# State space loop: the causal mask written into the decay banks by ScalarE instead of TensorE

## The diff under test

In the loop the mask matmul is gone. ScalarE copies the mask from SBUF into two PSUM banks with one instruction: banks 6 and 7 (sums 0 and 1) after the fourth tap, once VectorE has weighed the turned x, and banks 4 and 5 (sums 2 and 3) after the squares and the next pair's first tap. The matmuls of a sum are added to what lies there. Sums 2 and 3 now stand behind the projection of tile 1, and no longer ahead of it. Outputs and turned x start a bank with their first matmul only.

```diff
-                            nc.tensor.matmul(to[:, :], p.c16("ident"), p.c16("before_row"), start=True, stop=False)
-                            nc.tensor.matmul(to[:, :], pick(0), cumT[:R, half * 512:(half + 1) * 512], start=False, stop=False)
+                            nc.tensor.matmul(to[:, :], pick(0), cumT[:R, half * 512:(half + 1) * 512], start=False, stop=False, skip_group_check=True)
...
                                 ins = nc.tensor.matmul(y_of(b, head), decays[:, g, q * P:(q + 1) * P],
-                                                       dtx[:, 1 - r, b, head * 64:(head + 1) * 64], start=True, stop=True)
+                                                       dtx[:, 1 - r, b, head * 64:(head + 1) * 64], start=(g % 2 == 0 and q == 0), stop=True,
+                                                       skip_group_check=True)
...
-                            for g in range(4):
-                                if g == 2:
-
-                                    pe.wait_ge(s.square_ready.sem, s.square_ready.at(m + -2))
-                                decay_sums(m + -1, g)
+                            pe.wait_ge(s.row_mask_laid.sem, s.row_mask_laid.at(m + -1))
+                            decay_sums(m + -1, 0)
+                            decay_sums(m + -1, 1)
                         if has_a:
                             project(m, r, 1)
+                        if has_b:
+
+                            pe.wait_ge(s.mask_laid.sem, s.mask_laid.at(m + -1))
+                            decay_sums(m + -1, 2)
+                            decay_sums(m + -1, 3)
...
+                        def lay_mask(first, signal):
+                            nc.scalar.copy(p.psum[:, first * 512:(first + 2) * 512].rearrange("p (k n) -> p k n", k=2),
+                                           p.c16("before_row").rearrange("p (o n) -> p o n", o=1).broadcast_to([P, 2, 512])
+                                           ).then_inc(signal.up(trips), 1)
...
                             silu(m, r, 2)
                             tap(m, r, 4)
+
+                            act.wait_ge(s.dtx_ready.sem, s.dtx_ready.at(m * 2 + 1))
+                            lay_mask(6, s.row_mask_laid)
                             silu(m, r, 3)
...
                             tap(m + 1, 1 - r, 0)
                         if has_a:
+                            if has_b:
+
+                                act.wait_ge(s.square_ready.sem, s.square_ready.at(m + -1))
+                            lay_mask(4, s.mask_laid)
                             silu(m, r, 4)
```

More of the change, by code:

```diff
@@ L299 @@
     "sums_ready", "sums_used", "wq_ready", "wT_psum", "wT_ready", "spread_ready",
-    "masked_ready", "limits_ready", "limitsT_psum", "limitsT_ready", "exponents_ready", "values_spread",
+    "masked_ready", "row_mask_laid", "mask_laid", "limits_ready", "limitsT_psum", "limitsT_ready", "exponents_ready", "values_spread",
     "read_psum", "read_copied", "read_turned", "mask_ready", "seeded", "oT_rest_ready", "onward_ready",
@@ L2133, in decay_sums @@
                             pick = lambda sign: third[:R, sign, bass.ds(pair_m * 2 + head, 1)].broadcast_to([R, P])
-                            nc.tensor.matmul(to[:, :], p.c16("ident"), p.c16("before_row"), start=True, stop=False)
-                            nc.tensor.matmul(to[:, :], pick(0), cumT[:R, half * 512:(half + 1) * 512], start=False, stop=False)
+                            nc.tensor.matmul(to[:, :], pick(0), cumT[:R, half * 512:(half + 1) * 512], start=False, stop=False, skip_group_check=True)
                             for q in range(4):
                                 b = 4 * half + q
-                                ins = nc.tensor.matmul(to[:, q * P:(q + 1) * P], cumT[:R, b * P:(b + 1) * P], pick(1), start=False, stop=(q == 3))
+                                ins = nc.tensor.matmul(to[:, q * P:(q + 1) * P], cumT[:R, b * P:(b + 1) * P], pick(1), start=False, stop=(q == 3),
+                                                       skip_group_check=True)
                             ins.then_inc(s.decay_psum.up(trips), 1)
@@ L2163, in turn_x @@
                             for b in range(4 * half, 4 * half + 4):
-                                ins = nc.tensor.transpose(bank[6 + half][:, b % 4 * P:(b % 4 + 1) * P], xs[:, b * P:(b + 1) * P], p.c("ident"))
+                                ins = nc.tensor.matmul(bank[6 + half][:, b % 4 * P:(b % 4 + 1) * P], xs[:, b * P:(b + 1) * P], p.c("ident"),
+                                                       start=(b % 4 == 0), stop=True, is_transpose=True, skip_group_check=True)
                             ins.then_inc(s.x_turned.up(trips), 1)
```

## The computation

```python
xc, Bc, Cc = silu(causal_conv(x_ssm)), silu(causal_conv(Bm)), silu(causal_conv(Cm))   # 4 taps
decay = exp(dt * A)
dtx = dt[..., None] * xc
h = decay[..., None, None] * h + dtx[..., None] * B_t[:, :, None, :]      # for each token t
y = einsum('bhpn,bhn->bhp', h, C_t)
y = y * rsqrt(mean(y * y, axis=-1) + 1e-6) * silu(z)
return y.reshape(B, T, H * P) @ Wout.T
```

## Where the time went without the edit

| what | value |
|---|---|
| time, median of 3 runs | 1809.48 us |
| profiled execution, its own time | 1811.62 us |
| span of the profile | 1809.8 us |
| mean granted TensorE clock, share of full speed | 0.922 |
| busy in 270 to 335 us (65 us of the loop): TensorE / VectorE / ScalarE / GpSimd | 64.95 / 61.94 / 44.22 / 27.09 us |
| granted clock in 270 to 335 us | 1.00 |
| mask matmuls (L2134), all 64, durations that overlap | 24.4 us |
| output copy of ScalarE (L2255), mean of one, 128 x 1024 | 0.999 us |
| exponential of ScalarE (L2229), mean of one, 128 x 512 | 0.596 us |
| start of the output copy in three steps in a row | 279.83, 304.60, 329.37 us |

### Profiler output for the unedited kernel

How to read it: one execution, slowest core, us unless ns; L and a number is a source line. 1 busy time by engine, 2 the same in 40 slices (tenths; PEclk the granted TensorE clock), 3 DMA queues, 4 the chain that set the end, 5 groups by cost and what they waited for, 6 DMA issues and landing times. The chain is left out here.

```text
span 1809.8 us, 30480 instructions
## 1 busy us (share of the span) xinstructions
PE 1535.3 (85%) x11168; PEld 1117.0 (62%) x11168; DVE 1319.2 (73%) x2278; ACT 861.2 (48%) x1354; POOL 462.1 (26%) x531
## 2 busy tenths in 40 slices
PE   6899999999899998457778769989998768989864
PEld 5678888888797566122366534579986335746631
DVE  3289999999775774689888584557777843668687
ACT  3356777666524363544344412445666322526544
POOL 2233444433243341155305101320000000415200
PEclk9999999999999998778898989999999899999875
DMA  4000000001000000100010002010000320010000
GB/s 158 24 21 29 29 29 29 23 20 29 1 13 11 4 3 8 38 0 0 0 50 5 12 20 119 2 42 8 16 18 30 112 77 33 2 63 2 1 1 24
DMA packets 18294, 49.99 MB, mean 28 GB/s; under 512 B 2050, under 2 KB 8578, under 8 KB 17028
## 3 DMA queue, kind: packets, MB, share of 16 engines
q1 hardware_dynamic: 18180, 48.44, 8.0%
HBM read 47.39 MB, written 1.05 MB: 27 GB/s over the span
## 5 line engine op out<-in xcount | busy, mean ns | idle before, releaser
L2277 DVE SCALAR_TENSOR_TENSOR arena<-psum,arena 128x1016 f32<-128x1016 f32 (+2 forms) x240 | 303.5, 1265 | 35.9 <-ACT arena L2214 30.2
L915 DVE TENSOR_REDUCE limits<-psum 128x4 f32<-128x512 f32 (+2 forms) x256 | 148.0, 620 | 78.8 <-PE psum L770 48.7
L2123 PE MATMUL psum<-ssm_XT_hi,ssm_split 128*128 128x512 f32 x640 | 194.5, 406 | 11.8 <-POOL ssm_split L2082 5.7
L883 ACT ACTIVATE PT<-psum 128x1024 f32<-128x1024 f32 x112 | 108.6, 1021 | 105.7 <-PE psum L801 105.7
L2214 ACT ACTIVATE arena<-psum,arena 128x1024 f32<-128x1024 f32 x80 | 89.2, 1115 | 105.9 <-PE psum L2123 104.6
L2123 PEld LDWEIGHTS psum<-ssm_XT_hi,ssm_split 128*128 128x128 f32 x640 | 116.2, 191 | 37.1 <-POOL ssm_split L2082 11.0
L770 PE MATMUL psum<-K,QR 32*128 32x256 f32 (+1 forms) x320 | 112.7, 421 | 6.1 <-DVE limits L915 5.0
L2081 POOL TENSOR_TENSOR ssm_split<-arena,const 128x256 fp32r<-128x256 f32 x80 | 58.5, 731 | 198.9 <-PE psum L2123 196.0
L2123 PE MATMUL psum<-ssm_XT_lo,ssm_split 128*128 128x512 f32 x320 | 101.0, 397 | 0.0
L427 PE MATMUL psum<-const 128*128 128x512 bf16 x262 | 80.7, 421 | 15.1 <-PEq L610 4.1
L2968 POOL TENSOR_TENSOR fed<-dtx,b_all 128x1024 f32<-128x1024 f32 x16 | 67.3, 4208 | 83.6 <-DVE state L3045 51.6
(11 more groups left out here) (486 smaller groups left out, 3737.5 us busy)
## 6 DMA issues: line engine op xcount, KB each, us to landing
expert_mask<-in_expert_masks SPq DMA_DIRECT2D x32, 256.0 KB, 3.0
arena<-in_ssm_in SPq DMA_DIRECT2D x16, 384.0 KB, 3.1
arena<-in_L_xattn SPq DMA_DIRECT2D x1, 5120.0 KB, 16.0
arena<-in_ssm_in SPq DMA_DIRECT2D x16, 256.0 KB, 3.0
arena<-in_L_ffn SPq DMA_DIRECT2D x1, 2592.0 KB, 9.2
arena<-in_L_xattn SPq DMA_DIRECT2D x2, 1280.0 KB, 9.2
arena<-in_L_ffn SPq DMA_DIRECT2D x1, 2176.0 KB, 9.0
ssm_gated<-in_ssm_z SPq DMA_DIRECT2D x4, 512.0 KB, 5.4
```

The source lines that it names most:

```text
L883: nc.scalar.activation(PT[:, u % 2, 2 * k:2 * k + 2, :, :].rearrange("p r h q -> p (r h q)"), p.psum[:, (2 + 2 * k) * 512:(4 + 2 * k) * 51 ...
L915: ins = nc.vector.tensor_reduce(limits[:, u % 2, r, :, k], score_bank(r)[:, :].rearrange("p (h k) -> p h k", h=4)[:, :, lo:hi], AX.X, ALU. ...
L2123: ins = nc.tensor.matmul(bank[tile_bank(r, tile) + half][:, :], w_part(tile, kw, c), x_part(kx, c, slice(half * 512, (half + 1) * 512)), s ...
L2277: ins = nc.vector.scalar_tensor_tensor(out[:, :, ago:], product[:, :, :P - ago], tap, out[:, :, ago:], ALU.mult, ALU.add)
```

## Timing with the edit

The kernel now needs 0.84% more time.

The changed kernel takes 1824.63 us (median of 5 runs, 1822.55 to 1830.41), the kernel before 1810.28 us beside it (5 runs, 1808.7 to 1812.43). The ratio is 1.0084, with a 95% interval of 1.0068 to 1.0099: slower by 14 to 15 us (14.4 between the medians). The profiled execution took 1824.63 us, its span is 1822.8 us at a mean granted clock of 0.924 (0.922 before).

The account below looks back on a forecast made before the run. TensorE and VectorE were taken as nearly full, with the later exponentials delaying products and first mix in a closed loop: 15 steps x 1.1 us = 16.5 us, 1809.5 + 16.5 = 1826 us, range 1811 to 1836.

Parts of the forecast that it names:

- The delay at each station: ScalarE's chain in the loop: 1.56 us late at the SiLU, 1.24 at the tap, about 1.1 at products and first mix.
- The tap's term: ScalarE, next pair's first tap: 1.56 us of delay less 0.32 of idle time, leaving 1.24.
- 16.5 had been forecast: Whole loop: 15 full steps, each 1.1 us longer, add 16.5 us to 1809.5.
- mostly idle: ScalarE: the saving is paid on an engine said to be mostly idle, but not at this place.
- The price of a copy: ScalarE: each mask copy takes about 1.00 us, like the output copy; back-to-back instructions overlap by about 0.1 each.
- TensorE's saving is spent waiting: TensorE in the loop: about 0.9 us saved a step goes into a wait that recurs each step.
- The way to a faster kernel: Copies fit ScalarE's idle time; 0.9 us saved closes VectorE's gaps: 13 us, about 1797 us; faster by over 0.2%: chance 0.14.

## Looking back

### Why the prediction was right

**The main cause.** The two mask copies lengthen a chain through ScalarE that closes on itself once a step, and that made each step of the loop about 1.0 us longer: 15 steps of 0.97 us on the mean are 14.6 us, of a measured 14.4. In each step VectorE weighs the turned x with dt; ScalarE waits for that, lays the first mask, applies a SiLU, copies and squares the outputs, applies the next pair's first tap, lays the second mask, applies the last SiLU, switches its table and takes the exponentials; only then may TensorE write the products of C and B over the bank that an exponential has read, and VectorE mix them; and VectorE's work behind the mix leads to the next weighting of x. The exponentials came 1.90 us later after the weighted x than before (start to start 319.80 - 311.03 = 8.77 us, against 310.39 - 303.52 = 6.87). About 0.8 us of that fell into the time in which the finished exponential had lain waiting for TensorE (310.94 to 311.80). The rest, 1.13 us at the products, moved the first mix on VectorE, which now idles 0.91 us ahead of it in place of 0.23, and another 0.24 us before the sum of squares. The step grew from 24.77 to 25.77 us. With neither copies nor mask matmuls, in the new order, the kernel took 1807.5 us against 1810.3, so the new order and the start flags cost no more than the missing mask matmuls save. With the copies kept, and only the SiLU put ahead of the first of them, so that it fills ScalarE's wait, the step was 0.64 us shorter than in the changed kernel and the kernel took 1816.6 us, with 1811.4 for the kernel before beside it.

**The delay at each station.** The forecast was a delay of 1.56 us at the SiLU behind the first copy, 1.24 at the next tap, 1.9 at the exponentials, 1.1 at the products. Measured from the start of the weighting of x, before and after: 1.55 (0.12 to 1.67), 1.11 (3.33 to 4.44), 1.90, and 1.13 (8.28 to 9.41). The tap's term was too large by the overlap of neighbours, which had been taken off only at the end. For the same reason the second copy added 0.79 us between the tap and the exponentials, where 1.00 had been put; with the 0.3 us of overlap taken off, the sum came out at 1.9 all the same. The first mix moved by 1.01 (9.60 to 10.61), 0.1 less than the products, and that is the step's growth; 15 steps of 0.97 to 1.00 us are 14.6 to 15 us where 16.5 had been forecast. One reading was off without touching the sum: ScalarE was called mostly idle, but in the loop it was busy for 44.22 of 65 us, or 68%.

**The price of a copy.** The forecast took 1.00 us from the output copy of the same size, less 0.1 of overlap. The mask copy lasts 1.025 us on average and the next instruction starts 0.95 us after it (311.75 to 312.70). The Trainium skill, "ScalarE: Activation LUTs", section "What ACT_TABLE_LOAD costs", states for an ACTIVATE with immediate scale and bias 186 ns + 0.833 ns an element, and an overlap of about 93 ns between neighbours; for 1024 elements that gives an estimate of 1.04 us, and of 0.95 from start to start. The trace agrees with it for this copy: 1.025 and 0.95.

**TensorE's saving is spent waiting.** This held: with the mask matmuls put back beside the copies the kernel took 1826.8 us, ratio 1.0083 against 1.0084, the step was 25.74 us against 25.77, and TensorE's wait for the exponential only shrank from 0.96 to 0.51 us.

**What missed.** The way to a faster kernel was priced at 13 us: if the copies had been hidden, the 0.9 us that TensorE saves would close VectorE's gaps. That step was wrong for the order that the change has. With the mask matmuls and the copies both gone, the step fell by 0.15 to 0.20 us and the kernel by 0.21% (0.05 to 0.37%), some 3 to 4 us. Rows of the kernel before (VectorE's taps of tile 4, its first mix and its weighting of x, then the busy times of TensorE, its weight loads, VectorE, ScalarE and GpSimd from 270 to 335 us):

```profile
304.12 3.87 DVE L2277 SCALAR_TENSOR_TENSOR arena<-psum,arena 128x1016 f32<-128x1016 f32 x3
...
313.12 0.69 DVE L2287 TENSOR_TENSOR X<-psum,X 128x512 f32<-128x512 f32 x1 [0.23 <-PE psum L2148]
...
323.90 0.69 DVE L2295 TENSOR_TENSOR arena<-psum,arena 128x512 f32<-128x512 f32 x1 [0.44 <-PE psum L2164]
...
270.00:335.00 65.00, 64.95 (x413) 54.55 (x413) 61.94 (x58) 44.22 (x46) 27.09 (x34) 1.00 0.07 20
```

Tile 1, the second of the five that TensorE projects for a pair, needs banks that VectorE frees only when it ends the taps of the pair before's last tile, tile 4. Before the change, the four sums ahead of tile 1 filled the time until then and beyond. In the new order, with the masks gone, TensorE has two short sums there, waits 0.41 us for VectorE, and then has the other two sums between tile 1 and the products. So the loads for the products start 3.77 us after the taps of tile 4 end (305.46 to 309.23), where they started 3.81 us after them before (307.99 to 311.80). The first mix starts 4.98 us after them (310.44) and did so 5.13 before (313.12): of the 0.9 us saved, 0.15 arrived, and the gap ahead of that mix shrank from 0.23 to 0.08 us. Whether the old place of sums 2 and 3 would have passed on more was not tried. The other two gaps stayed. That of 0.20 us at the second mix goes with the pace of the products: the two mixes start 0.89 us apart in both kernels and one lasts 0.69. That of 0.44 us before the weighted x seems to hang on another path, from VectorE's own tile 1 through a projection, the outputs and the turned x: from the first mix to it pass 10.78 us before, 10.77 without masks and 10.79 in the changed kernel. This path is read from the order of the instructions, and no run tested it.

The Trainium skill, "Perfetto Trace Analysis", section "Identifying the Most-Contended Engine", advises to optimize the engine with the highest occupancy first, and to judge TensorE by its rate of arithmetic (MFU) and its weight loads, not by the busy time of its matmuls. By weight loads TensorE was at 54.55 of 65 us before the change and VectorE at 61.94 of 65; by that reading VectorE is the fuller one, and the run without masks is in line with it.

**Also not foreseen:** the costs of the two copies do not add up. With the copy into banks 4 and 5 alone, and the mask matmuls back for sums 0 and 1, the kernel took 1810.6 us (ratio 1.0000). With the copy into banks 6 and 7 alone, and the mask matmuls back for sums 2 and 3, it took 1814.2 us (1.0021), and those 4 us did not come by way of the exponentials: TensorE never waited for one, but two mask matmuls more stood between tile 1 and the products than in the kernel without masks. With both copies it took 1824.6 us (1.0084). The delays of the exponentials do nearly add up (0.78, 0.95, and 1.90 for both); what is there only once is the room of 0.86 us ahead of the products.

### What to carry to other kernels

An engine that is idle a third of the time, as ScalarE was here, is not free where it stands on the loop's chain: follow the chain from the instruction that is to move to the next engine's wait, and compare the added time with the room at that wait. Here there was room for one copy of 1.02 us a step and not for two. Before relieving an engine that looks full, look up what its next instruction would wait for if it came earlier. If an added wait must stand in a fixed order, put the work that is already ready ahead of it: one exchange of two instructions gave back about 0.6 us of the 1.0 us a step.

### What the runs showed of the hardware

ScalarE's copy of a bf16 constant from SBUF, read twice over, into two PSUM banks as f32 takes 1.025 us for 128 x 1024 elements, as long as its f32 copy from PSUM to SBUF (0.99 us) within 4%. The two differ in source, destination, type and repeated read at once, so no run tells what each of these costs by itself. The mask copy didn't slow VectorE beside it: the three taps of a tile on VectorE take 3.87 us with a mask copy running beside them and without. The switch of ScalarE from SiLU to exponential costs 1.3 us from start to start (318.50 to 319.80), with no further pause around it.
